# Keys and values of three batches ahead of the queries, the first context tile split in halves, and 32 constant products in front

### Which function is being tuned?

```python
def block(x, ctx, mask, g_x, g_f, Wq, Wk, Wv, Wo, w_gate, w_up, w_down, ln_w):
    # x: 16 x 100 x 512, ctx: 16 x 361 x 512, 16 query heads and 4 key/value heads of 32
    q = (layernorm(x) @ Wq) / sqrt(32)
    k, v = ctx @ Wk, ctx @ Wv                   # 512 -> 128 each
    s = q @ k.T + alibi + mask                  # per head
    x = x + tanh(g_x) * (softmax(s) @ v) @ Wo
    qw = round(w / mean(abs(w))) clipped to -1..1      # w_gate, w_up, w_down
    h = rms_norm(silu(qx @ qw_gate) * (qx @ qw_up)) * ln_w   # qx: 8-bit layernorm(x)
    return x + tanh(g_f) * bit_linear(h, w_down)
```

### What was edited?

It loads the contexts of batches 0 to 2, the key weights and the identity ahead of or between the blocks of x, and the value weights on ACT's queue; it runs `ctx_step` of batches 0, 1 and 2 ahead of the query projections on all engines; it splits the context tile of batch 0 in halves; it issues 32 products over a tile of ones in front of the first step; it moves buffers so that these can live side by side; x tile 0 is turned in `bank4`; and it shifts the steps at which weight chunks are summed. The diff, cut to its core:

```diff
+HALF = 2 * SK + 1
+FIRST = 3
-ABS_AT = {2: 5, 4: 6, 6: 7, 8: 8, 10: 9, 12: 10, 14: 11}
+ABS_AT = {4: 5, 6: 6, 8: 7, 10: 8, 11: 9, 13: 10, 14: 11}
...
# SP
+            sp.wait_ge(pads_set, 1)
+            load_ct(0)
+            for a in range(C):
+                sp.dma_start(wk_f[32 * a:32 * a + 32, :, :], wk[:, a, :].rearrange("(i c) n -> i c n", c=C)).then_inc(wk_in, 16)
+            sp.dma_start(ident[:, :], eye).then_inc(ident_in, 16)
+            load_ct(1)
             for k in range(XG):
                 sp.dma_start(xt[0][:, k, :], x[k]).then_inc(x_first[k], 16)
-            sp.dma_start(ident[:, :], eye).then_inc(const_in, 16)
+            load_ct(2)
             for i in range(2):
-                sp.dma_start(wq_f[:, 2 * i:2 * i + 2, :], wq[:, 2 * i:2 * i + 2, :]).then_inc(wq_in, 16)
+                sp.dma_start(wq_f[:, 2 * i:2 * i + 2, :], wq[:, 2 * i:2 * i + 2, :]).then_inc(wq_in[i], 16)
...
             load_x(1)
-            for dst, src in ((wk_f, wk), (wv_f, wv)):
...
+            load_ct(3)
+            load_ct(4)
             load_x(2)
+            load_ct(5)
             load_x(3)
...
             for s in range(B // XG):
                 if s == B // XG - 1:
-                    load_ct(CT_BUFS)
+                    load_ct(2 * CT_BUFS)
                 store_q(s)
-                if s == 0:
-                    sp.wait_ge(pads_set, 1)
-                if s < CT_BUFS:
-                    load_ct(s)
...
-            for b in range(B):
-                if b > 0 and b + CT_BUFS < B:
+            for b in range(FIRST, B):
+                if b > FIRST and b + CT_BUFS < B:
                     load_ct(b + CT_BUFS)
...
# ACT
+            for a in range(C):
+                act.dma_start(wv_f[32 * a:32 * a + 32, :, :], wv[:, a, :].rearrange("(i c) n -> i c n", c=C)).then_inc(wv_in, 16)
+            act.wait_ge(consts_set, 1)
+            copy_high(unused, minus_half)
+            act.wait_ge(pads_set, 1)
+            split_ctx(0)
+            act.wait_ge(wv_in, 16 * C)
+            copy_high(wv_h[:, :, :], wv_f[:, :, :]).then_inc(wv_high, 1)
+            act.wait_ge(wk_in, 16 * C)
+            copy_high(wk_h[:, :, :], wk_f[:, :, :]).then_inc(wk_high, 1)
+            ctx_step(0)
+            ctx_step(1)
+            x_high(0)
+            load_abs(0)
+            for c in range(C):
+                act.wait_ge(wq_in[c // 2], 16)
+                copy_high(wq_h[:, c, :], wq_f[:, c, :]).then_inc(wq_high, 1)
+            ctx_step(2)
+            load_abs(1)
...
-                if b == 0:
+                if b == FIRST:
                     load_abs(ABS_EARLY)
...
# DVE
+            nc.vector.memset(xl0[:, 0, :].bitcast(F32), 1.0).then_inc(warm_set, 1)
...
+            ctx_low(0)
+            dve.wait_ge(wv_high, 1)
...
+            dve.wait_ge(wk_high, 1)
...
+            ctx_low(1)
             stats_x(0, 0)
+            keys_low(0)
             norm_x(0, 0)
+            ctx_low(2)
+            keys_low(1)
             x_low(0)
             for c in range(C):
                 dve.wait_ge(wq_high, c + 1)
                 nc.vector.tensor_tensor(wq_l[:, c, :], wq_f[:, c, :], wq_h[:, c, :].bitcast(F32), ALU.subtract).then_inc(wq_low, 1)
+            keys_low(2)
...
# PE
+            pe.wait_ge(warm_set, 1)
+            for i in range(32):
+                nc.tensor.matmul(bank4[i % 4][:, 0:HQ], xl0[:, 0, 0:P], xl0[:, 0, :], start=True, stop=True)
+            pe.wait_ge(ident_in, 16)
+            pe.wait_ge(wv_low, 1)
+            pe.wait_ge(first_low, 1)
+            ctx_step(0)
+            ctx_step(1)
+            turn_x(0)
+            ctx_step(2)
+            for s in range(B // XG):
+                project_q(s, AHEAD[s])
+                if s == 0:
+                    pe.wait_ge(v_ready, FIRST)
+                    pe.wait_ge(kl_ready, FIRST)
+                if s + 1 < B // XG:
+                    turn_x(s + 1)
+                project_q(s, REST[s])
...
-            for b in range(B):
+            for b in range(FIRST, B):
                 ctx_step(b)
```

More of the change, by code:

```diff
@@ L150, in flamingo_block @@
     p_t = new("p_t", [KT, UNITS, HQ], F32)
-    (cth1, ctl1), e = over(r_p, ("cth1", [P, CTW], F32R), ("ctl1", [P, CTW], F32R))
+    (cth1, ctl1), r_x = over(r_p, ("cth1", [P, CTW], F32R), ("ctl1", [P, CTW], F32R))
     cth, ctl = [cth0, cth1], [ctl0, ctl1]
     end_a = place[0]
-    (wq_f, wq_h, wq_l, xh1, abs_a0, abs_a1), e = over(
-        r_w, ("wq_f", [P, C, D], F32), ("wq_h", [P, C, D], F32R), ("wq_l", [P, C, D], F32R),
-        ("xh1", [P, C, HQ], F32R), ("abs_a0", [P, F], F32), ("abs_a1", [P, F], F32))
+    (wq_h, wq_l, xh1, abs_a0, xt0), e = over(
+        r_w + size([P, FIRST, 2, SKP], F32R), ("wq_h", [P, C, D], F32R), ("wq_l", [P, C, D], F32R),
+        ("xh1", [P, C, HQ], F32R), ("abs_a0", [P, F], F32), ("xt0", [SQ, XG, D], F32))
     assert e <= r_o
+    (wq_f, abs_a1, xh0, xt1), e = over(
+        r_a, ("wq_f", [P, C, D], F32), ("abs_a1", [P, F], F32), ("xh0", [P, C, HQ], F32R), ("xt1", [SQ, XG, D], F32))
+    assert e <= r_p
     (k_all,), e = over(r_w, ("k_all", [P, B, 2, SKP], F32R))
@@ L164, in flamingo_block @@
     abs_bufs = [abs_a0, abs_a1, *abs_b]
-    (xl0, xl1, xt0), e = over(r_v, ("xl0", [P, C, HQ], F32R), ("xl1", [P, C, HQ], F32R), ("xt0", [SQ, XG, D], F32))
+    (xl0, xl1), e = over(r_v + size([KT, FIRST, 3 * P], F32), ("xl0", [P, C, HQ], F32R), ("xl1", [P, C, HQ], F32R))
     assert e <= r_c
-    (xh0, xt1), r_x = over(r_p, ("xh0", [P, C, HQ], F32R), ("xt1", [SQ, XG, D], F32))
-    assert r_x <= end_a
     xh, xl = [xh0, xh1], [xl0, xl1]
@@ L218, in flamingo_block @@
     gate_in, gate_t = cols(2), cols(2)
+    unused = cols(1)
     minus_half, minus_round = cols(1), cols(1)
@@ L256, in flamingo_block @@
         const_in = sem("const_in")
-        wq_in, wkv_in = sem("wq_in"), sem("wkv_in")
+        ident_in = sem("ident_in")
+        first_high, first_low = sem("first_high"), sem("first_low")
+        wq_in, wk_in, wv_in = [sem(f"wq_in{i}") for i in range(2)], sem("wk_in"), sem("wv_in")
         wo_in = sem("wo_in")
@@ L260, in flamingo_block @@
         pads_set = sem("pads_set")
+        warm_set = sem("warm_set")
         gate_done = sem("gate_done")
@@ L364, in load_x, with load_ct @@
                 sp.dma_start(xt[s % 2][:, :, :], x[s * XG:(s + 1) * XG].rearrange("b q d -> q b d")).then_inc(x_in[s % 2], 16)
+            def load_ct(b):
+                if b >= CT_BUFS:
+                    sp.wait_ge(ctl_ready, b - CT_BUFS + 1)
+                sp.dma_start(ct[b % CT_BUFS][:, 0:C * SK], ctx_t[b].rearrange("(p c) s -> p (c s)", p=P)).then_inc(ct_in[b % CT_BUFS], 16)
+            sp.wait_ge(pads_set, 1)
[4 more added lines that the diff above has]
+            load_ct(1)
             for k in range(XG):
                 sp.dma_start(xt[0][:, k, :], x[k]).then_inc(x_first[k], 16)
-            sp.dma_start(ident[:, :], eye).then_inc(const_in, 16)
+            load_ct(2)
             for i in range(2):
-                sp.dma_start(wq_f[:, 2 * i:2 * i + 2, :], wq[:, 2 * i:2 * i + 2, :]).then_inc(wq_in, 16)
+                sp.dma_start(wq_f[:, 2 * i:2 * i + 2, :], wq[:, 2 * i:2 * i + 2, :]).then_inc(wq_in[i], 16)
             for dst, src in ((gate_in, gates.rearrange("(a n) -> a n", a=1).broadcast_to([P, 2])),
@@ L374, in _ @@
             load_x(1)
-            for dst, src in ((wk_f, wk), (wv_f, wv)):
-                for a in range(C):
-                    sp.dma_start(dst[32 * a:32 * a + 32, :, :], src[:, a, :].rearrange("(i c) n -> i c n", c=C)).then_inc(wkv_in, 16)
+            load_ct(3)
+            load_ct(4)
             load_x(2)
+            load_ct(5)
             load_x(3)
@@ L659, in x_high @@
                         act.wait_ge(q_done, (s - 1) * HPG)
-                    copy_high(xh[s % 2][:, c, :], bank[c][:, 0:HQ]).then_inc(xh_ready, 1)
+                    copy_high(xh[s % 2][:, c, :], (bank4 if s == 0 else bank)[c][:, 0:HQ]).then_inc(xh_ready, 1)
             def load_abs(n):
@@ L690, in split_ctx @@
                     act.wait_ge(k_done, b - 1)
[L691 to L707, removed]
-                else:
[L709 to L720, removed]
+                if b == 0:
+                    copy_high(cth[0][:, 0:HALF], ct[0][:, 0:HALF]).then_inc(first_high, 1)
+                    copy_high(cth[0][:, HALF:CTW], ct[0][:, HALF:CTW]).then_inc(cth_ready, 1)
+                else:
+                    copy_high(cth[b % 2][:, :], ct[b % CT_BUFS][:, :]).then_inc(cth_ready, 1)
             def ctx_step(b):
@@ L725, in ctx_step @@
                     load_abs(ABS_AT[b] + 1)
-                if 0 < b < B - 1:
+                if b + 1 < B and b not in (FIRST - 1, FIRST):
                     split_ctx(b + 1)
@@ L741, in ctx_step @@
                         load_abs(ABS_EARLY + 1)
-                if b == 0:
+                if b == FIRST:
                     load_abs(ABS_EARLY)
+            for a in range(C):
[17 more added lines that the diff above has]
```

(82 more changed lines are left out.)

### What does the profiler show before the change?

The page is one execution under the profiler, slowest core; times in us unless marked ns, Lnnn a source line. Parts: engine busy times, 40 slices in busy tenths (PEclk is TensorE's granted clock), DMA queues, the critical chain, the costliest instruction groups (busy, mean ns, idle before and its releaser), DMA issues.

```text
span 509.3 us, 8029 instructions
## 1 busy us (share of the span) xinstructions
PE 460.7 (90%) x2696; PEld 293.2 (58%) x2710; DVE 368.9 (72%) x677; ACT 327.4 (64%) x583; POOL 234.3 (46%) x254
## 2 busy tenths in 40 slices
PE   0899998899997999999989989988998999999955
PEld 0789998799954555555544544444454445455522
DVE  4788573567677888989878964577777677887762
ACT  1466657676655666766665676677777777777760
POOL 1100000000156677767478721176677677777630
PEclk9999999999999999999998999999999999999989
DMA  7779989999759889997797603015333333333323
GB/s 202 197 234 396 367 282 417 292 268 361 178 103 212 179 194 229 242 226 166 169 206 162 171 2 105 1 31 135 86 82 94 93 87 80 91 89 88 73 52 71
DMA packets 62976, 85.48 MB, mean 168 GB/s; under 512 B 37378, under 2 KB 48850, under 8 KB 61278
## 3 DMA queue, kind: packets, MB, share of 16 engines
q1 hardware_dynamic: 57758, 59.87, 46.7%
q0 software_dynamic: 3456, 12.58, 8.7%
q10 hardware_dynamic: 1728, 12.58, 7.1%
HBM read 57.94 MB, written 9.85 MB: 133 GB/s over the span
## 4 chain that ended last, share of the span: by engine, by line
PE 52%; DVE 18%; ACT 13%; DMA 9%; issue 6%; SPq 1%; POOL 1%; ACTq 0%; POOLq 0%; DVEq 0%
PE bank L1318 13%; PE wide L1499 8%; PE bank L1419 5%; PE wide L1391 5%; PE bank L1405 5%; PE bank L1422 5%; PE bank L1509 4%; PE wide L1345 4%; DVE row_max L1054 4%; DMA qs<-nm_t 2%; ACT p_t L752 2%; DVE nm_q L1061 2%; DMA ct<-ctx_t 2%; DMA mask_u<-mask 2%; ACT act L865 1%
## 5 line engine op out<-in xcount | busy, mean ns | idle before, releaser
L1054 DVE TENSOR_REDUCE row_max<-wide 100x2 f32<-100x722 f32 x128 | 109.8, 902 | 22.5 <-PE wide L1391 22.0
L752 ACT ACTIVATE p_t<-bank 121x400 f32<-121x400 f32 x192 | 91.4, 506 | 51.5 <-PE bank L1405 48.6
L1499 PE MATMUL wide<-w_q,xq 128*128 128x512 bf16 x372 | 85.3, 380 | 3.9 <-DVE h L1169 2.8
L593 POOL TENSOR_TENSOR z<-h,lnw 128x512 f32<-128x512 f32 x48 | 61.1, 1274 | 15.5 <-DVE h L1169 14.9
L1499 PEld LDWEIGHTS wide<-w_q,xq 128*128 128x128 bf16 x384 | 35.5, 98 | 51.8 <-DVE h L1169 8.2
L544 POOL DMA_DIRECT2D quant_in<-w_ffn x24 | 14.3, 597 | 94.7 <-PE bank L1372 88.2
L1405 PE MATMUL bank<-qs,ks 103*121 103x400 f32 x144 | 51.6, 387 | 6.9 <-ACT p_t L752 3.7
L883 ACT ACTIVATE z<-z,small 128x1024 f32<-128x1024 f32 x24 | 29.6, 1235 | 29.6 <-DVE small L1203 29.6
L1509 PE MATMUL bank<-w_q,yq 128*128 128x512 bf16 x190 | 45.3, 389 | 3.4 <-DMA yq<-y_int 2.9
L1405 PEld LDWEIGHTS bank<-qs,ks 103*121 103x121 f32 x144 | 25.1, 181 | 37.2 <-issue 17.5
L1391 PE MATMUL wide<-ks,qs 101*100 101x362 f32 x192 | 45.0, 337 | 1.6 <-ACT nm_t L652 0.4
(11 more groups left out here) (169 smaller groups left out, 990.0 us busy)
## 6 DMA issues: line engine op xcount, KB each, us to landing
quant_in<-w_ffn POOLq DMA_DIRECT2D x24, 512.0 KB, 5.9
ct<-ctx_t SPq DMA_DIRECT2D x16, 722.0 KB, 9.3
abs_b<-w_ffn ACTq DMA_DIRECT2D x7, 1024.0 KB, 8.7
ks<-k_all SPq DMA_DIRECT2D x36, 181.0 KB
q_scratch<-qhl SPq DMA_DIRECT2D x16, 400.0 KB, 7.2
abs_a<-w_ffn ACTq DMA_DIRECT2D x5, 1024.0 KB, 8.0
qs<-q_scratch SPq DMA_DIRECT2D x12, 400.0 KB
xb<-x SPq DMA_DIRECT2D x12, 256.0 KB, 2.8
```

Of the source, the lines that this page charges most:

```text
L593: nc.gpsimd.tensor_tensor(z[par][0:rows, c], h[0:rows, c], lnw[0:rows, c], ALU.mult).then_inc(z_done, 1)
L752: nc.scalar.activation(p_t[:, j, :], bank[j % 2][0:KT, 0:HQ], ACT.Exp).then_inc(exp_done, 1)
L1054: nc.vector.tensor_reduce(row_max[b % 2][:, 2 * u:2 * u + 2], wide[u % 2][0:SQ, :, 0:SK], AX_X, ALU.max).then_inc(s_maxed, 1)
L1499: mm = nc.tensor.matmul(wide[j % 2][0:rows, m, :], xq[par][:, c, 0:rows], w_q[:, m * C + c, 512 * j:512 * j + 512], start=(c == 0), stop=( ...
```

### What were the times without the change?

| what | value |
|---|---|
| median of 3 runs | 508.92 us (506.94 to 509.4) |
| profiled execution, its own time / span | 511.31 us / 509.3 us |
| PE busy | 460.7 us (90%) |
| DVE busy | 368.9 us (72%) |
| ACT busy | 327.4 us (64%) |
| POOL busy | 234.3 us (46%) |
| PE's first instruction, a transpose of x, waits for the last constant transfer until | 13.24 us |
| chain that ended last | PE 52%, DVE 18%, ACT 13%, DMA 9%, issue 6% |

### What was predicted before the run?

It took TensorE's wait for data in the opening, then ScalarE's and VectorE's loop, as the bounds. Batch 3 starts 7 us ahead, a stall of about 4 at chunk 5 leaves 6: 508.9 - 6 = 503 us, range 498.5 to 508.5.

### Faster or slower?

Slower: a run takes 0.63% more time than it did.

The changed kernel is slower: 513.58 us against 508.74 us (medians of 20 runs each), ratio 1.0063 with a 95% interval of 1.0037 to 1.0088. The forecast was 503. The profiled execution of the changed kernel took 512.42 us (span 510.4), about 1 us under its median; the one of before took 511.31, 2.6 us above its own. So the two profiles differ by 1.1 us at the end where the medians differ by 4.8, and the stretches up to the attention show the loss better than the ends do.

The account below looks back on a forecast made before the run.

Parts of the forecast that it names:

- The start: Opening: three steps of keys and values done there, first product at 9 to 10 us, first query product at about 26.5.
- The clock of the opening: First 18 query products: 0.34 us each before, 0.18 at the later spacing; the slow spacing counted as 2.8 us.
- From there the projections took 43.5 us ... so they end at about 67.3: Query projections: 43.5 us as before, less 2.8 of slow spacing, from about 26.5; batch 3 then starts at about 67.3.
- The stall at chunk 5: Chunk 5 is loaded after step 3, summed after step 4: ScalarE stalls about 4 us, batch 6 starts near 85.3.
- The score steps ... pass it on to the end.: Score steps behind batch 6, limited by TensorE: they pass the remaining 6 us on to the end, 503 us.
- The strongest counter-case: Opening bound by transfers and VectorE, clock falling back, first query product at 33 us, chunk 5 stall: 510 us; slower given 0.08.
- the 7 us lead at step 3: Start of batch 3, behind the query projections: about 67.3 us where it was 74.5 before, 7 us ahead.

### Why was the prediction wrong?

The changed kernel took 513.58 us against 508.74, a ratio of 1.0063 (interval 1.0037 to 1.0088), where 503 was forecast with 508.5 as the upper end. In what follows step n makes the keys and values of batch n, x tile n (0 to 3) is the input of the queries of four batches, and a chunk is 1 MB of feed-forward weights that ACT sums between the steps. The main cause is that x tiles 2 and 3 arrive late: the change put the contexts of batches 3 to 5 in front of or between them in SP's queue, though ACT reads the first of these contexts only at 69.6 us. By an estimate, x tile 2 should land near 37 us (TensorE is free for it at 41.6, and 5.0 us passed between its landing and its turning) and tile 3 near 48. The load of tile 2 took 19.4 us and landed at 41.0. With all x tiles ahead of these contexts, each of which was loaded behind a store of queries, and all else of the change kept, the kernel took 507.16 us, a ratio of 0.9899 to the kernel before (0.9851 to 0.9947).

- **The start.** The forecast had three steps of keys and values done in the opening, their first product at 9 to 10 us and the first query product at about 26.5. The trace has 9.47 and 26.08. Right, though partly by luck: of the 4.6 MB (which count the key and value weights too) the query weights landed last, at 19.5 us and not at 23, since the transfers were faster than the assumed 200 GB/s, and the work behind them took 6.6 us and not the 3.5 that the forecast left for it.
- **The clock of the opening.** About 2.8 us of slow query products were to go, and went: they run 0.18 us apart from the second on. The 32 constant products are not needed for it: without them the first query product came at 26.24 us, at full clock all the same, because the key and value products ahead of it had come to full pace by themselves at 14.1 us, 4.3 us after the first of them.
- **The step that failed: "From there the projections took 43.5 us ... so they end at about 67.3".** A duration was carried over from the kernel before, though the loads that feed this stretch had been put in another order. Measured: 74.5. Of the difference of 7.2 us, 4.4 are idle time before x tile 2 and 3.4 come from 6.8 us at half clock behind it, less 0.4 for the earlier start (7.4 in sum). With the x tiles ahead, step 3, the first behind the queries, started at 67.8 us: the number of the forecast, once the loads are in time. In the changed kernel itself tile 3 cost no wait, since TensorE was late by then. But moving tile 2 alone was not enough (513.0 us): a gap of 4.3 us then opened for tile 3, whose last packet landed at 53.8 us, where it was 40.9 with both tiles ahead.
- **The stall at chunk 5.** ACT was to wait about 4 us for chunk 5, which is summed in step 4; it waited 3.9, and step 3 to step 6 took 18.3 us where 18.0 was forecast. Right, as a step. But summing chunks 5 to 7 a step later, which removed this wait, left the time at 513.87 us: the waits moved to later transfers (0.8, 2.3 and 2.8 us).
- **"The score steps ... pass it on to the end."** Missed as well. From step 6 to the first product of attention the kernel before took 51.3 us and the changed one 55.0. Of the 3.7 us between them, 1.4 fall between steps 6 and 8, where ACT waited 1.3 us for chunk 6; 1.5 fall in step 8, which ran 3.4 us at half clock (6.6 us, not 5.1); the other 0.7 come later, where the changed order has five sums of weight chunks behind the start of step 8 and the old one four. With each weight chunk loaded by half only, step 8 started at 97.6 us instead of 104.3 and the kernel took 506.23 us (ratio 0.9886). So in this stretch too the transfer engines, 0.94 to 1.04 busy from 75 to 105 us, set part of the pace: moving three steps forward takes little off what they must bring before step 8 (29.1 MB had moved when it started, 30.3 in the kernel before).
- **The strongest counter-case** was 510 us by a late first query product. The time ended on that side, and the stall at chunk 5 that this case counted in was there. But its main step was not: the product came at 26.08 us and not at 33, and it was x tile 2 that was late.

What stays open: even with all x tiles ahead, the 7 us lead at step 3 is spent by the start of attention (143.2 us against 142.7 before, in one profile each), while the timed runs say 1.0% faster. Up to there the profile tells where it went: steps 3 to 7 took 31.9 us against 26.5, with waits of ACT of 3.8 and 3.5 us for chunks 5 and 6 and 3.4 us at half clock, and step 8 again ran 3.4 us at half clock. The stretch from there to the end took 361.7 us in that profile and 366.6 in the one of before, which was a run 2.6 us above its median with 3.4 us at half clock at 266.6 us. In the profiles of the changed kernel and its other variants it took 361.3 to 364.7 us. Whether part of this is more than the scatter of single runs was not tried.

### What carries over to other kernels?

When work is moved forward on the engines, write down for every load its issue, what stands ahead of it in its queue, and the time at which it is first used, and keep the queue in the order of first use: here one order of the same loads made the change cost 0.6%, the other, which also held three of them back, made it save about 1% (interval 0.5% to 1.5%). A stage's old duration may be carried into the sum only if its loads keep their place. Where the transfer engines are as busy as here (0.94 to 1.04), a wait that is taken away tends to turn up at the next load, so count bytes up to a milestone too.

### What did the runs show of the hardware?

An idle TensorE of 4.3 to 4.4 us was followed at once by 6.8 us at half clock in two orders of the loads in which an x tile came late (from 46.3 us in the changed kernel, from 60.3 with tile 2 alone moved), so such a gap cost nearly twice its length. The length of the gap alone does not tell: an idle 1.64 us (with half of each weight chunk) was followed by 3.4 us at half clock, an idle 2.14 us (with tile 2 alone moved) by none, and an idle 5.86 us (without the 32 products) went with 10.2 us of it. In the opening the record of the granted clock reads 1.00 throughout, also from 18.09 to 24.23 us in the kernel before, where the products run at the slow pace; there the pace has to be read from the spacing of the products. The Trainium skill's page "TensorE: Matmul & The Clock Gate", section "What's actually happening", has the same two levels, 1.2 and 2.4 GHz. The spacings agree roughly: 400 columns in 0.33 us are 1.2 columns a nanosecond, and in 0.18 us they are 2.2.

The x tiles are slow to move beside other loads. With no context ahead of it in its queue, x tile 2 (0.8 MB) still spent 12.9 us in transfer (23.7 to 36.6) while chunks 0 and 1 moved on the other queue; tile 3 took 5.0 us (35.9 to 40.9) in the same run, where chunk 2 came only at 40.1. The Trainium skill's page "DMA: Bandwidth & Descriptors", section "Why a DMA increments its semaphore by 16 and not by 1", says that a load over 100 partitions is spread over 10 of the 16 transfer engines. The packets of the changed kernel agree: contexts 3 to 5 have 128 packets each, which would be 8 for each of 16 engines, and the 384 move in groups of 96, 208 and 80 (16.1 to 22.5, 23.7 to 33.6 and 37.1 to 42.6 us). The last 80 would be those of the 10 engines on which context 5 stands behind x tile 2. That this narrow spread makes the x tiles slow is not shown by a run of its own.
